# Toeplitz products with swapped operands, and GELU output turned through a DRAM scratch

**Profile.** How to read it: one execution, slowest core, us unless ns; L and a number is a source line. 1 busy time by engine, 2 the same in 40 slices (tenths; PEclk the granted TensorE clock), 3 DMA queues, 4 the chain that set the end, 5 groups by cost and what they waited for, 6 DMA issues and landing times.

```text
span 680.9 us, 13868 instructions; the slowest of 8 cores (674.1 to 680.9 us)
## 1 busy us (share of the span) xinstructions
PE 624.0 (92%) x4848; PEld 595.0 (87%) x4848; DVE 459.0 (67%) x1008; ACT 450.4 (66%) x977; POOL 408.9 (60%) x469
## 2 busy tenths in 40 slices
PE   1929898999899999999889999999899999999898
PEld 1319898899889999899889999899889999899897
DVE  7741466678775577678765577678775677688776
ACT  8416776588766666688756666678766766388453
POOL 1140599556375699466365699466375699466355
PEclk9969999999999999999989999999999999999899
DMA  7947700100087600100076600100176200000023
GB/s 191 241 102 124 173 1 1 49 26 1 4 252 218 187 4 1 49 26 2 20 236 207 199 2 1 50 25 2 28 246 213 91 1 1 1 1 2 1 109 136
DMA packets 40252, 54.93 MB, mean 81 GB/s; under 512 B 17766, under 2 KB 29760, under 8 KB 39728
## 3 DMA queue, kind: packets, MB, share of 16 engines
q1 hardware_dynamic: 40064, 51.16, 26.5%
q10 hardware_dynamic: 120, 2.89, 1.8%
HBM read 37.11 MB, written 16.93 MB: 79 GB/s over the span
## 4 chain that ended last, share of the span: by engine, by line
PE 71%; DVE 8%; DMA 7%; POOL 6%; issue 3%; SPq 3%; ACT 2%; DVEq 0%; POOLq 0%; ACTq 0%
PE ps L944 12%; PE ps L868 6%; PE ps L787 5%; PE ps L869 5%; PE ps L870 5%; PE ps L829 5%; PE ps L834 4%; PE ps L830 4%; PE ps L831 4%; POOL x L515 4%; PE ps L853 4%; PE ps L919 4%; PE ps L815 3%; PE ps L806 3%; PE ps L879 3%
## 5 line engine op out<-in xcount | busy, mean ns | idle before, releaser
L515 POOL TENSOR_TENSOR x<-x,turn 100x322 f32<-100x322 f32 x128 | 158.9, 1265 | 19.8 <-DVE turn L1242 15.1
L494 POOL TENSOR_TENSOR gates<-G,gates 64x256 fp32r<-64x256 f32 x168 | 119.9, 713 | 82.7 <-ACT gates L607 75.7
L541 POOL TENSOR_TENSOR parts<-turn,parts 128x400 fp32r<-128x400 f32 (+1 forms) x84 | 85.7, 1021 | 68.5 <-ACT parts L696 67.5
L1242 DVE TENSOR_TENSOR turn<-ps,turn 100x322 f32<-100x322 f32 x128 | 63.1, 494 | 62.4 <-ACT turn L616 62.1
L616 ACT ACTIVATE turn<-ps 100x322 f32<-100x322 f32 x128 | 56.3, 441 | 66.8 <-PE ps L834 66.2
L868 PE MATMUL ps<-gates,parts 128*100 128x256 f32 x324 | 95.3, 294 | 1.6 <-DVE x L1300 1.3
L869 PE MATMUL ps<-gates,parts 128*100 128x256 f32 x324 | 90.9, 281 | 0.0
L870 PE MATMUL ps<-gates,parts 128*100 128x256 f32 x324 | 90.5, 279 | 0.0
L787 PE MATMUL ps<-toep,xring 128*100 128x128 f32 x542 | 69.2, 279 | 18.3 <-DMA toep<-kdram 14.9
L829 PE MATMUL ps<-Wh,parts 128*100 128x322 f32 x256 | 83.7, 327 | 1.3 <-DVE turn L1242 0.9
L1327 DVE TENSOR_TENSOR turn<-ps,w1c 128x400 f32<-128x400 f32 (+1 forms) x84 | 46.9, 558 | 53.7 <-PE ps L919 51.4
(11 more groups left out here) (154 smaller groups left out, 1577.1 us busy)
## 6 DMA issues: line engine op xcount, KB each, us to landing
out_dram<-turn SPq DMA_DIRECT2D x80, 200.0 KB, 2.7
xring<-in_xc_dram SPq DMA_DIRECT2D x30, 400.0 KB, 5.0
x<-in_xt_dram SPq DMA_DIRECT2D x60, 192.0 KB
x<-in_xt_dram ACTq DMA_DIRECT2D x1, 2712.0 KB
toep<-kdram SPq DMA_DIRECT2D x8, 224.0 KB, 6.7
xring<-in_xc_dram SPq DMA_DIRECT2D x7, 200.0 KB, 4.8
G<-in_xc_dram SPq DMA_DIRECT2D x1, 1400.0 KB, 28.6
turn<-in_xc_dram SPq DMA_DIRECT2D x1, 1250.0 KB, 30.9
```

Source lines behind the costliest of these rows:

```text
L494: pool.tensor_tensor(gates[r, GL + at:GL + at + n, r], G[r, GP * g:GP * g + n, :], gates[r, GH + at:GH + at + n, r].bitcast(F32), ALU.subt ...
L515: pool.tensor_tensor(dst, dst, glu[s % 2][0:TK].rearrange("p c f -> p f c"), ALU.add).then_inc(residual_added, 1)
L541: pool.tensor_tensor(vl[:, g % VSLOTS, 0:n, :], vw[:, g % 2, 0:n, :], vh[:, g % VSLOTS, 0:n, :].bitcast(F32), ALU.subtract).then_inc(v_low ...
```

**Starting point.**

| | before |
| --- | --- |
| time, median of 2 runs | 681.15 us (679.55 to 682.75) |
| the profiled execution's own time, slowest core's span | 682.73 us, 680.9 us |
| TensorE: matmuls, weight loads | busy 624.0 us (92%), 595.0 us (87%) |
| VectorE, ScalarE, GpSimd | busy 459.0, 450.4, 408.9 us |
| chain of waits, by engine | PE 71%, DVE 8%, DMA 7%, POOL 6%, issue 3%, SPq 3%, ACT 2% |
| granted TensorE clock, mean of each core | 0.982 to 0.987 |
| HBM read, written | 37.11 MB, 16.93 MB |

**Computes.**

```python
u = x.transpose(0, 3, 1, 2).reshape(b * t, c, f)      # b 8, c 64, f 161, t 400
# _s4d(u): along the channels, for each frequency h
y = irfft(rfft(u, n=2 * L) * rfft(K, n=2 * L))[..., :L] + u * Dskip   # L = 64: a 64x64 Toeplitz matrix each h
y = gelu(y)
y = einsum('ch,bhl->bcl', Wout, y) + bout             # mixing: 161 frequencies to 322
y = y[:, :161] * sigmoid(y[:, 161:])
x = y.reshape(b, t, c, f).transpose(0, 2, 3, 1) + x
g = sigmoid(conv1x1(layernorm(x, w0, b0), Wg, bg))    # layernorm over (c, f) of each token
x = conv1x1(x, Wi, bi)
return conv3x1(layernorm(x * g, w1, b1), Wc, bc)
```

**Patch.**

- The Toeplitz product swaps its operands: the 128x128 block is the weight and the 100 tokens stream, so that the output has a pair's (frequency, channel) on 128 partitions and tokens along the row.
- GELU writes groups into a ring of 7 slots; each group is stored to a DRAM scratch, 400 bytes a run, and mixing loads it back with frequencies on the partitions, 8 channels at a time, into 3 slots (2 for the last 33 frequencies). The split of the last frequencies is made before the store.
- The transposes of z, their copies, and GpSimd's subtraction in each mixing round are gone. ScalarE and VectorE split z from SBUF.
- Rings: output 3 to 7 slots, sigmoid and product buffers of the mixing 2 to 4, with PSUM banks to match.
- The next chunk's Toeplitz products run 10 groups ahead of the convolution in place of 2; input loads are moved into the mixing and the gating; output stores are issued 5 steps behind in place of 3.
- In the setup, ten stores of chunk 0 are issued by ScalarE; two blocks of the Toeplitz tile serve as scratch, and their clearing comes later.

```diff
-OSLOTS = 3
+OSLOTS = 7
...
+ZSLOTS = 7
+ZHSLOTS = 2
+GLUSLOTS = 4
+MIX_BANKS = (6, 2, 0, 4)
...
-LEAD = 2
+AHEAD = 10
+STORE_LAG = 5
+ACT_STORES = 10
...
-        z = sb("z", [P, C, F])
+        zbuf = sb("zbuf", [P, (ZSLOTS + ZHSLOTS + 2 * ZIN + OSLOTS) * GP * TK])
+        zrT = sb("zrT", [KR, RIN, LU, TK], F32R)
...
+            def store_z(j, g):
+
+                n = pairs_of(g)
+                slot = z_slot(j, g)[0]
+                if g < REST_AT:
+                    sp.wait_ge(gelu_done, NG * j + g + 1)
+                    sp.dma_start(bass.AP(zd.tensor, (j * H0 + 2 * GP * g) * C * TK, [[TK, P], [2 * C * TK, n], [1, TK]]),
+                                 zs[:, slot, 0:n, :]).then_inc(z_stored[slot], 16)
+                else:
+                    r = P if n > 1 else C
+                    at = 2 * GP * (g - REST_AT) * C * TK
+                    high = rest_slot(j, g)[0]
+                    sp.wait_ge(rest_highs_ready, NREST * j + g - REST_AT + 1)
+                    sp.dma_start(bass.AP(zrd.tensor, (2 * j) * HR * C * TK + at, [[TK, r], [2 * C * TK, n], [1, TK]]),
+                                 zhi[0:r, high, 0:n, :]).then_inc(rest_high_stored[high], 16)
+                    sp.wait_ge(rest_lows_ready, NREST * j + g - REST_AT + 1)
+                    sp.dma_start(bass.AP(zrd.tensor, (2 * j + 1) * HR * C * TK + at, [[TK, r], [2 * C * TK, n], [1, TK]]),
+                                 zs[0:r, slot, 0:n, :]).then_inc(z_stored[slot], 16)
+
...
+            def load_z(j, u):
+
+                n = NLU * j + u
+                sp.dma_start(zin[:, n % ZIN, :, :], zd[j, :, LU * u:LU * u + LU, :]).then_inc(z_in[n % ZIN], 16)
+
+            def load_rest(j, u):
+
+                n = NLU * j + u
+                if n == 0:
+                    sp.wait_ge(ones_set, 1)
+                dst = zrT[:, n % RIN, :, :].bitcast(F32)
+                sp.dma_start(dst[0:2 * HR], zrd[j, :, :, LU * u:LU * u + LU, :].rearrange("a r l t -> (a r) l t"))\
+                  .then_inc(rest_in[n % RIN], 16)
+                sp.dma_start(dst[2 * HR:3 * HR], zrd[j, 0, :, LU * u:LU * u + LU, :]).then_inc(rest_in[n % RIN], 16)
+
...
+            for g in range(ACT_STORES, REST_AT):
+                store_z(0, g)
...
+                if j == 0:
+                    for g in range(REST_AT, NG):
+                        store_z(0, g)
...
+                    z_of_chunk_stored(0)
+                    load_z(0, 0)
+                    load_z(0, 1)
+                    load_rest(0, 0)
+                    load_rest(0, 1)
+                    load_z(0, 2)
...
+                for u in range(2, NLU):
+                    sp.wait_ge(mixing_done, NSUB * j + LU // 2 * (u - 1))
+                    load_rest(j, u)
+                    if u + 1 < NLU:
+                        load_z(j, u + 1)
+                    if more and u - 2 < len(XUNITS):
+                        load_x(j + 1, 0, u - 2)
                 if more:
-                    for u in range(len(XUNITS)):
-                        load_x(j + 1, 0, u)
-                    for u in range(len(XUNITS) - 1):
-                        load_x(j + 1, 1, u)
+                    for g in range(8):
+                        store_z(j + 1, g)
+                        if g % 2 and g // 2 < len(XUNITS) - 1:
+                            load_x(j + 1, 1, g // 2)
+                        if g == 6:
+                            load_x(j + 1, 1, len(XUNITS) - 1)
+                    store_z(j + 1, 8)
+                    load_x(j + 1, 2, 0)
+                lag = STORE_LAG if more else 3
                 for step in range(NG + 3):
-                    if more and step == 1:
-                        load_x(j + 1, 1, len(XUNITS) - 1)
-                    for u, (slot, n) in enumerate(XUNITS):
-                        before = XSLOTS + slot + n - 1
-                        if more and step == (before - LEAD if before >= EARLY else 1):
-                            load_x(j + 1, 2, u)
-                    if step >= 3:
-                        store(j, step - 3)
                     if more and step < NG:
                         load_tokens(j + 1, step)
-
+                    if more and 1 <= step < REST_AT - 8:
+                        store_z(j + 1, step + 8)
+                    if more and REST_AT - 8 < step < NG - 7:
+                        store_z(j + 1, step + 7)
+                    if more and step in (2, 4, 5):
+                        load_x(j + 1, 2, (0, 0, 1, 0, 2, 3)[step])
+                    if step >= lag:
+                        store(j, step - lag)
+                    if more and step == NG - 4:
+                        z_of_chunk_stored(j + 1)
+                        load_z(j + 1, 0)
+                        load_rest(j + 1, 0)
+                        load_z(j + 1, 1)
+                        load_rest(j + 1, 1)
+                        load_z(j + 1, 2)
...
+            def rest_low(j, g):
+
+                n = pairs_of(g)
+                pool.wait_ge(rest_highs_ready, NREST * j + g - REST_AT + 1)
+                z = zs[:, z_slot(j, g)[0], 0:n, :]
+                pool.tensor_tensor(z, z, zhi[:, rest_slot(j, g)[0], 0:n, :], ALU.subtract).then_inc(rest_lows_ready, 1)
+
+            for g in range(REST_AT, NG):
+                rest_low(0, g)
...
-                def low(i):
-
-                    pool.wait_ge(rest_highs_ready, NLG * j + i + 1)
-                    pool.tensor_tensor(zr[0:TK, (i + 1) % 2, :, HR:2 * HR], z[0:TK, LG * i:LG * i + LG, H0:F],
-                                       zr[0:TK, (i + 1) % 2, :, 0:HR], ALU.subtract).then_inc(rest_lows_ready, 1)
-
...
                     pool.tensor_tensor(vl[:, g % VSLOTS, 0:n, :], vw[:, g % 2, 0:n, :],
                                        vh[:, g % VSLOTS, 0:n, :].bitcast(F32), ALU.subtract).then_inc(v_low_ready, 1)
+                    if not tail and REST_AT <= g + 8 < NG:
+                        rest_low(j + 1, g + 8)
...
             def gelu(j, g):
-                nf = freqs_of(g)
+                n = pairs_of(g)
+                slot, before = z_slot(j, g)
                 act.wait_ge(s4d_done, NG * j + g + 1)
-                act.activation(z[0:TK, :, 2 * GP * g:2 * GP * g + nf],
-                               ps[0:TK, conv_bank(j, g), 0:C * nf].rearrange("p (h l) -> p l h", h=nf),
+                if before:
+                    act.wait_ge(z_stored[slot], before)
+                act.activation(zs[:, slot, 0:n, :], ps[:, conv_bank(j, g), 0:TK * n].rearrange("p (n t) -> p n t", n=n),
                                ACT.Gelu).then_inc(gelu_done, 1)
+
+            def rest_high(j, g):
+
+                n = pairs_of(g)
+                slot, before = rest_slot(j, g)
+                act.wait_ge(gelu_done, NG * j + g + 1)
+                if before:
+                    act.wait_ge(rest_high_stored[slot], before)
+                    act.wait_ge(rest_lows_ready, NREST * j + g - REST_AT + 1 - ZHSLOTS)
+                act.activation(zhi[:, slot, 0:n, :].bitcast(F32R), zs[:, z_slot(j, g)[0], 0:n, :],
+                               ACT.Copy).then_inc(rest_highs_ready, 1)
...
                 for i in range(NLG + 1):
                     if i < NLG:
-                        act.wait_ge(z_transposed, NLG * j + i + 1)
+                        n = NLU * j + i // 2
+                        if i % 2 == 0:
+                            act.wait_ge(z_in[n % ZIN], 16 * (n // ZIN + 1))
                         if i >= 2:
                             act.wait_ge(mixing_done, NSUB * j + 2 * i - 2)
-                        act.activation(zh[:, i % 2, :, :], ps[:, 2 + i % 2, 0:LG * TK].rearrange("p (l t) -> p l t", l=LG),
+                        act.activation(zh[:, i % 2, :, :], zin[:, n % ZIN, LG * (i % 2):LG * (i % 2) + LG, :],
                                        ACT.Copy).then_inc(z_high_ready, 1)
-                        act.wait_ge(rest_transposed, NLG * j + i + 1)
-                        act.activation(zrT[0:KR, i % 2, :, :],
-                                       ps[0:KR, i % 2, 0:LG * TK].rearrange("p (l t) -> p l t", l=LG),
-                                       ACT.Copy).then_inc(rest_evacuated, 1)
-                        if i + 2 < NLG:
-                            last_parts(i + 2)
...
@@ -725,6 +840,14 @@
                 act.wait_ge(lags_stored[k], 16)
             for g in range(NG):
                 gelu(0, g)
+                if 1 <= g <= ACT_STORES:
+                    slot = z_slot(0, g - 1)[0]
+                    act.wait_ge(gelu_done, g)
+                    act.dma_start(bass.AP(zd.tensor, 2 * GP * (g - 1) * C * TK, [[TK, P], [2 * C * TK, GP], [1, TK]]),
+                                  zs[:, slot, :, :]).then_inc(z_stored[slot], 16)
+                if g - 1 >= REST_AT:
+                    rest_high(0, g - 1)
+            rest_high(0, NG - 1)
...
+                if j and g == 0:
+                    pe.wait_ge(glu_ready, NSUB * j - 2)
...
```

(178 more changed lines are left out.)

42 lines of the change are left out of this document (3 added, 39 removed).

**Outcome.** The kernel now needs 22.6% more time.

| | before | after |
| --- | --- | --- |
| time, median | 682.11 us (10 runs) | 836.26 us (830.53 to 838.98, 12 runs) |
| ratio after to before | | 1.2258 (95% interval 1.2228 to 1.2289) |
| span of the slowest core, profiled | 680.9 us | 833.9 us |
| TensorE matmuls | 624.0 us, 92% | 624.0 us, 75% |
| DMA packets, bytes | 40252, 54.93 MB | 100057, 98.00 MB |

What follows compares the result with a forecast made beforehand. It took GpSimd's two adds as the mixing's new limit, 2.6 us a round; 681 - 31 - 6 + 10 + 3 = 657, leaned to 653 us for ScalarE's saved copies, 8 times in 10 between 633 and 674.

Steps and rivals of the forecast that it cites:

- the detour of z through DRAM: Storing z to DRAM and loading it back: 10 us added for chunk 0, 1 us at each of three other starts.
- The prediction's case for a slower kernel: Last phase turns DMA-bound, each chunk's mixing waits 15 us and more for z: about 697 us; slower had chance 0.06.
- The start: Chunk 0's store and load of z follow the last GELU and can't be hidden: 10 us added.
- The mixing: Sixteen rounds per chunk, four chunks: 3.09 us a round falls to 2.6 with GpSimd's two adds as limit, 31 us off.
- ScalarE's saved copies: Copies ScalarE no longer makes: reason to lean a little lower, from 657 to 653 us.
- The Toeplitz products: Streaming 100 columns in place of 128 saves about 1.9 us in each of three chunks: 6 us off.
- The boundaries: At the three later chunk starts, z loads queue behind output stores, tokens and z: 1 us each, 3 us added.

**Why the prediction was wrong.**

It forecast 653 us, a gain of 28 us, and the kernel took 836 us, 154 us more than before.

The step that failed is the price of the detour of z through DRAM: 10 us at the start and 1 us at each of the three chunk boundaries, 13 us in all. Measured, the first mixing began 55 us later, and the three periods from one mixing's start to the next grew by 33.6, 33.6 and 35.3 us, although every mixing had become shorter. I counted bytes (8 MB a chunk; it is 43.07 MB in all, 10.8 MB a chunk) and named the runs of 400 bytes, and took both as a small delay in a queue with room; I put no price on a short store. **The main cause of the slowdown is that z is written to DRAM in runs of 400 bytes, which fill all 16 DMA engines (share 1.01 at 175 GB/s in a last phase, 0.68 at 203 GB/s before) so that inputs and outputs queue behind them (an output store lands in 7.7 us in place of 2.7): with the same bytes stored in runs of 1,600 bytes, and so in an order that the mixing doesn't read, and everything else kept, the kernel took 731.9 us, 104 of the 154 us less.** With runs of 800 bytes it took 733.2 us, and with the 400-byte runs moved to the load of the first 128 frequencies 733.7 us; so neither the bytes nor short runs as such make that loss, but short writes. The Trainium skill, "DMA: Bandwidth & Descriptors", section "Specifications", puts the shortest transfer at line rate at 512 bytes, with a read-modify-write below it. For the stores the runs agree on the length, slow at 400 bytes and not at 800; they show no such read, as the HBM bytes read are 60.36 MB with either run, so that mechanism isn't shown here. What in a short write takes the time (its length, where it begins, or how many go to neighbouring addresses at once) no run separates.

Point by point:

- The prediction's case for a slower kernel, a last phase bound by DMA in which each mixing waits 15 us and more for z, about 697 us, named the right mechanism. The size was not right: 33.6 to 35.3 us for each of three, and 55 us for the start, which that case left out. I gave a slower kernel a chance of 0.06 although the page before already had the last phases as the DMA's busiest stretches.
- The start: 10 us were forecast; GpSimd's first add of the first mixing came at 131.4 us in place of 76.4 us. With 1,600-byte runs it is at 102.4 us, so 29 of the 55 us are short writes. The other 26 us are there with long runs too; the chain there waits 7.87 and 1.90 us for stores of the last frequencies and then 6.92 us for their load. No run took these 26 us apart.
- The mixing: 0.49 us a round off, 31 us in all, was forecast, with two adds of 1.265 us as the limit; 13 us came: a round went from 3.09 to 2.79 us, and from its first to its last add a mixing from 48.3 to 44.8 us in chunks 1 to 3. GpSimd did become the limit, but at 1.425 us for an add and not at 1.265. VectorE's subtraction used to read one operand from PSUM (0.560 us) and reads both from SBUF now (0.981 us). In the changed kernel the 97 adds that overlap such a subtraction by more than 0.3 us take 1.475 us on average and the 29 that don't overlap one at all 1.267 us; before the change adds took 1.266 us with such an overlap and 1.264 us without. The Trainium skill, "SBUF — State Buffer", section "Who interferes with whom", says that a VectorE instruction with two SBUF inputs contends with a GpSimd instruction that reads SBUF; the trace agrees, with these numbers. No run took that overlap away by itself. The 4 us more for ScalarE's saved copies had no row behind them: its busy time fell from 450.4 to 399.8 us, but GpSimd was the limit.
- The Toeplitz products: 6 us off were forecast, nothing came. Sixteen of them took 1.75 us before and 1.79 us after. 28 columns less stream, but the weight is a block of 128 columns in place of 100, and in these early products its load takes 192 ns in place of 167 ns, at a granted clock of 1.00 in both kernels. I had priced the streaming alone; that the load is what ate the gain fits these times, and no run tested it.
- The boundaries: with nearly all stores of z of chunks 1 to 3 left out, the periods are still 161.6, 155.7 and 157.4 us against 155.3, 153.7 and 151.2 us before. There the chain waits 9.29 us (9.05 us with 1,600-byte runs) for an output store behind which, through a slot of the output ring, the last evacuation and then the first split of the next mixing stand. So even with free stores these periods bring no gain as the change stands.

Of the 50 us that remain with 1,600-byte runs, the traces put 26 us at the start and 11.4, 6.2 and 12.1 us on the three periods, and take 6.1 us off the last chunk. Of the 29.7 us on the periods 15.2 us are gone when the stores of z of chunks 1 to 3 are all but left out.

That the shared issuing queue makes the main loss is ruled out: with the main stores of z issued by ScalarE in its place the kernel took 852.5 us. For the 9 us wait at the boundaries the order in that queue is the likely cause, by the kernel's text; no run changed it.

**What to carry to other kernels.**

Before data is turned through DRAM, look at the contiguous run on the written side: put the long runs on the store and let the load gather the short ones; here that was worth the same 100 us (836.3 to 733.7 us, the last 33 frequencies left out of order) as not having short runs at all. Where a DMA share near 1 stands beside low GB/s, as 1.01 beside 175 here, suspect the packets and not the bytes, and look at what every other transfer pays. Here even long runs left the kernel 7% slower than before. And count what an operand moved from PSUM to SBUF does to the engine beside it, as well as the weight load that grows when a matmul's operands are swapped.

**What was not expected of the hardware.**

- A 400-byte write is not slow by itself: in the changed kernel, where few are in flight (415 to 420 us), such packets take 25.0 ns on average; with the engines full of them (465 to 475 us) 59.1 ns, and the 1,600-byte packets of the outputs then take 209 ns in place of 71. Of all its 50,560 packets of this size 61% still take 24 ns or less: the mean of 55.2 ns comes from long ones, of up to 1.55 us in that last phase. What they queue for isn't shown.
- TensorE pays twice: from 465 to 475 us it ran nothing, and the granted clock was 0.50, 1.2 of 2.4 GHz. Work behind such a wait can run at the low level, and not only its first part: behind a wait that ended at 444.17 us eight Toeplitz products still ran at a granted clock of 1.00, then nine convolution matmuls took 2.10 us at 0.56; nine take 1.34 us at 1.00 in the same kernel's last chunk.
